# Merging the ranked lists between the top-k rounds, with token ids in their own DRAM table

**Profile.** One profiled execution on the slowest core, in us unless ns is written; L12 is line 12 of the kernel. 1 busy time (PEld: TensorE's weight loads), 2 busy tenths in 40 slices (PEclk: granted clock), 3 DMA queues, 4 the chain that ended last, 5 costly groups with the idle time before them and its releaser, 6 DMA issues. The chain is left out here.

```text
span 654.0 us, 13799 instructions
## 1 busy us (share of the span) xinstructions
PE 541.5 (83%) x4770; PEld 482.6 (74%) x4770; DVE 357.9 (55%) x1215; ACT 299.2 (46%) x745; POOL 346.7 (53%) x424
## 2 busy tenths in 40 slices
PE   4779899999999999985000699999999999989980
PEld 3578788888888888863000599999999999989870
DVE  2645449999999999999997022222222222222220
ACT  0156476777777777762002244444444444433430
POOL 3355555666665556641120756666556666655431
PEclk9869789999999999996555699999999999999995
DMA  8991000200020002002902188988989899878722
GB/s 234 359 363 60 10 17 18 91 17 18 18 82 18 18 19 81 18 18 87 324 1 49 55 238 240 253 239 245 254 231 251 239 255 241 241 216 232 206 24 24
DMA packets 79720, 91.55 MB, mean 140 GB/s; under 512 B 8453, under 2 KB 53158, under 8 KB 79654
## 3 DMA queue, kind: packets, MB, share of 16 engines
q1 hardware_dynamic: 67455, 76.88, 36.6%
q0 software_dynamic: 10752, 12.64, 11.6%
q10 hardware_dynamic: 1447, 1.18, 0.8%
HBM read 75.21 MB, written 15.47 MB: 139 GB/s over the span
## 5 line engine op out<-in xcount | busy, mean ns | idle before, releaser
L994 ACT ACTIVATE probT<-score_ps,b1T 128x128 f32<-128x128 f32 x384 | 109.8, 368 | 170.2 <-PE score_ps L1224 170.2
L1224 PE MATMUL score_ps<-xT,w 128*128 128x128 f32 x1024 | 133.2, 284 | 0.5 <-DVE xT L865 0.5
L1224 PEld LDWEIGHTS score_ps<-xT,w 128*128 128x128 f32 x1024 | 127.4, 199 | 1.5 <-DVE xT L865 0.9
L484 POOL DMA_INDIRECT out_dram<-x,meta x48 | 77.6, 1617 | 88.5 <-DVE x L882 64.6
L882 DVE TENSOR_SCALAR x<-bank,meta 128x256 f32<-128x256 f32 x48 | 23.2, 484 | 156.0 <-DMA out_dram<-x,meta 132.2
L419 POOL TENSOR_TENSOR prob<-top,prob 128x1232 f32<-128x1232 f32 x32 | 72.0, 2249 | 22.5 <-DVE top L638 22.5
L1118 PE MATMUL score_ps<-proj,probT 124*128 124x34 f32 (+2 forms) x640 | 77.7, 271 | 0.1
L1118 PEld LDWEIGHTS score_ps<-proj,probT 124*128 124x128 f32 (+1 forms) x640 | 77.2, 194 | 0.3 <-ACT probT L926 0.3
L466 POOL DMA_INDIRECT meta<-table,slot_of x48 | 47.3, 985 | 32.4 <-DMA table<-prob 18.1
L392 POOL TENSOR_SCALAR ln_var<-ln_mv 128x1 f32<-128x1 f32 (+1 forms) x40 | 9.3, 234 | 100.4 <-DVE ln_mv L669 69.6
L596 DVE MAX8 m<-work 112x8 f32<-112x256 f32 x128 | 53.6, 419 | 3.4
(11 more groups left out here) (180 smaller groups left out, 901.6 us busy)
## 6 DMA issues: line engine op xcount, KB each, us to landing
w<-in_L_ffn_W_dram SPq DMA_DIRECT2D x160, 256.0 KB, 3.8
xall<-in_L_ffn_W_dram SPq DMA_DIRECT2D x60, 256.0 KB, 3.9
proj<-in_L_ffn_W_dram SPq DMA_DIRECT2D x20, 256.0 KB, 3.8
xall<-in_x_dram SPq DMA_DIRECT2D x8, 512.0 KB, 10.3
normed<-x SPq DMA_DIRECT2D x32, 128.0 KB, 1.7
out_dram<-xall SPq DMA_DIRECT2D x8, 512.0 KB, 3.7
table<-prob ACTq DMA_DIRECT2D x2, 384.0 KB, 4.8
meta<-table,slot_of POOLq DMA_INDIRECT x48, 3.7
```

The costliest lines, as they stand in the source:

```text
L484: pool.indirect_dma_start(out_rows, bass.IndirectOffsetOnAxis(ap=meta[:, e, 0:1].bitcast(U32), axis=0), yo[:, e % 2, :], None, compute_op= ...
L994: act.activation(hT[:, e % 2, m, :], h_psum[e % 2][:, m, :], ACT.Gelu, bias=b1T[:].rearrange("p n c -> p (n c)")[:, NM * e + m:NM * e + m + 1]
L1224: mm = pe.matmul(h_psum[e % 2][:, m, :], w1[e % W][:, sl, k, c::2], xgT[:, e % 2, k, :], start=(k == 0), stop=(k == KC - 1))
```

**Starting point.**

| what | us |
|---|---|
| three executions | 662.31, 653.7, 656.21 (median 656.21) |
| the profiled execution | 655.85, span 654.0 |
| stretch 160 to 286 (126 us): attention beside top-k | DVE busy 119.38, PE 121.91, ACT 90.72, POOL 76.21 |
| stretch 296 to 330 (34 us): last steps and last group | DVE busy 33.67, PE 7.46, POOL 6.05 |
| stretch 330 to 360 (30 us): last group, merge, slots | DVE busy 24.99, PE 0.66, POOL 5.12 |
| stretch 460 to 560 (100 us): experts | PE busy 100.00, DVE 24.64, POOL 63.88 |
| issues of a gather of (id, weight) pairs (48) | 0.985 each on POOL |
| chain that ended last | DMA 35% of the span, of it scatters 34% |

**Reference program.**

```python
x = x + tanh(g_xattn) * xattn(layernorm(x), ctx)      # x: 4 x 1024 x 256, ctx: 4 x 77 x 256, 16 heads, causal
xf = layernorm(x).reshape(4096, 256)
logits = xf @ Wr.T                                    # 48 experts
vals, idx = top_k(logits.T, 128)                      # each expert takes the 128 tokens with the largest logits
w = softmax(vals, axis=-1)
xg = xf[idx]                                          # 48 x 128 x 256
h = gelu(einsum('ecd,esdm->ecsm', xg, W1) + b1)       # 4 slices of 256 x 256 per expert
y = (einsum('ecsm,esmk->ecsk', h, W2) + b2).reshape(48, 128, 256) * w[..., None]
x = x + tanh(g_ffn) * zeros_like(xf).at[idx].add(y)
```

**Change tried.** Lists are no longer merged six at a time near the end. One list is folded into a running list at a time (7 merges of 1 + 14 instructions; the last one belongs to the final merge as before, the other six, 90 instructions, are spread): four instructions of a fold in each step from step 18 to 33, three in each of the last three steps, and the rest in the last group's rounds. FIND_INDEX8 moves to right behind its own MATCH_REPLACE8. Ids are kept as integers, each piece with its offset added as it is filed, and SP stores them by group into a table `idtab`; the first six experts gather their ids from it, and their weights later. The two POOL operations on all ids at the end become one copy for seven lists during the last group and one for the eighth. The reduction of the eight slot masks over lists and the addition of the base are dropped from DVE; PE sums them with nine accumulating matmuls. PE then runs 18 matmuls of the identity with itself. The order of POOL's gathers around the first scatters is changed.

```diff
-META = 9
-AHEAD = 6
-LEAD = 3
+META = 7
+EARLY = 5
+WARM = 18
+JUMP = 6
+FIRST = 6
+FOLD = 1 + 2 * SORT
...
-                pool.tensor_copy(lidx_by_step[:, q:q + 1, :], i8[:, v:v + 1].rearrange("p a r w -> p a (r w)")
-                                 ).then_inc(s["filed"], 1)
+                pool.tensor_scalar(ids_by_step[:, q:q + 1, :], i8[:, v:v + 1].rearrange("p a r w -> p a (r w)"),
+                                   listbase[:, q // LT:q // LT + 1], None, ALU.add).then_inc(s["filed"], 1)
...
-            pool.tensor_tensor(ids_f, lidx[:], listbase[:].rearrange("p (l a) -> p l a", a=1)
-                               .broadcast_to([LP, NG, CAP]), ALU.add).then_inc(s["ids_done"], 1)
-            pool.wait_ge(s["ids_done"], 1)
-            pool.tensor_copy(tab[:, :, :, 0].bitcast(U32), ids_f).then_inc(s["ids_done"], 1)
+            def table_ids(a, b):
+
+                pool.wait_ge(s["filed"], 2 * LT * b + 4)
+                pool.tensor_copy(tab[:, a:b, :, 0].bitcast(U32), ids[:, a:b, :]).then_inc(s["tab_ids"], 1)
+
+            pool.wait_ge(s["pt_ps"], len(GROUPS) * NT)
+            table_ids(0, NG - 1)
...
+            table_ids(NG - 1, NG)
...
-            for e in range(LEAD):
-                gather_meta(e)
-            for e in range(AHEAD):
-                gather_tokens(e)
-                if e + LEAD < META:
-                    gather_meta(e + LEAD)
+            for e in range(3):
+                gather_ids(e)
+            for e in range(4):
+                gather_tokens(e)
+                if e + 3 < FIRST:
+                    gather_ids(e + 3)
+            pool.wait_ge(s["table_stored"], 32)
+            gather_meta(0)
+            gather_tokens(4)
+            gather_meta(1)
             pool.wait_ge(s["out_stored"], 16 * 2 * B)
...
+            def fold(n=1):
+
+
+                for i in range(folded[0], min(folded[0] + n, FOLD * (NG - 2))):
+                    l, stage, part = 1 + i // FOLD, (i % FOLD + 1) // 2, (i % FOLD + 1) % 2
+                    a, b = folds[(stage + 1) % 2], folds[stage % 2]
+                    if stage == 0:
+                        dve.wait_ge(s["filed"], 2 * LT * (l + 1) + 4)
+                    if i and (stage == 0 or part == 0):
+                        dve.wait_ge(s["premerge"], i)
+                    if stage == 0:
+                        ins = dve.tensor_tensor(b, a if l > 1 else lval[:, 0, :], lval[:, l, ::-1], ALU.max)
+                    else:
+                        ins = compare(dve, a, b, 1, CAP >> stage, part)
+                    ins.then_inc(s["premerge"], 1)
+                    folded[0] += 1
...
             def step(k):
                 q, at = k - PICK, (k - PICK) % LT
-                picking = k >= PICK
+                picking, folding = k >= PICK, k > PICK + 2 * LT
                 if there(k, SLAG):
                     tops(k - SLAG)
                 if picking:
                     if at == 0:
                         load_logits(q // LT)
                     most_of(q, at, 0)
+                    if folding:
+                        fold()
                     take_out(q, at, 0)
+                    places_of(q, at, 0)
                     most_of(q, at, 1)
-                    places_of(q, at, -1)
+                    if folding:
+                        fold()
                     take_out(q, at, 1)
-                    places_of(q, at, 0)
+                    places_of(q, at, 1)
                     most_of(q, at, 2)
...
+                if folding:
+                    fold()
                 if picking:
-                    places_of(q, at, 2)
+                    take_out(q, at, 3)
                 if there(k, OLAG):
                     second_aggr(k - OLAG)
                 if picking:
-                    take_out(q, at, 3)
+                    places_of(q, at, 3)
+                if folding:
+                    fold()
...
-            then(dve.tensor_reduce(place, above.rearrange("p l c -> p c l"), AX.X, ALU.add))
-            then(dve.tensor_tensor(place, place, base_f, ALU.add))
...
-            pe.wait_ge(s["merge"], MERGE_PLACE)
-            pe.matmul(bank[0][:, 0:E], place, both[:], start=True, stop=True).then_inc(s["turn"], 1)
+            pe.wait_ge(s["consts"], C_MERGE)
+            pe.matmul(bank[0][:, 0:E], base_f, both[:], start=True, stop=False)
+            for g in range(NG):
+                pe.wait_ge(s["merge"], MERGE_CUTS + g + 1)
+                mm = pe.matmul(bank[0][:, 0:E], above[:, g, :], both[:], start=False, stop=(g + 1 == NG))
+            mm.then_inc(s["turn"], 1)
+            for _ in range(WARM):
+                pe.matmul(bank[3][:, 0:P], ident[:], ident[:], start=True, stop=True)
```

More of the change, by code:

```diff
@@ L72 @@
 PICK = GLAG + LT
-META = 9
-AHEAD = 6
-LEAD = 3
-ORDERING = list(enumerate((level, stage, part) for level in range(3) for stage in range(SORT + 1)
-                          for part in range(2 if stage or level == 1 else 1)))
+META = 7
[4 more added lines that the diff above has]
+FOLD = 1 + 2 * SORT
 V_CTX = 1 + KC
@@ L94 @@
 A_KEYS = A_GATE + HR
-MERGE_LIM, MERGE_SUM, MERGE_PLACE = 21, 39, 58
+MERGE_LIM, MERGE_SUM, MERGE_CUTS = 21, 39, 48
 def chunk(i):
@@ L137, in build @@
     table = nc.dram_tensor("table", [E * NL * CAP, 2], F32, kind="Internal").ap()
+    idtab = nc.dram_tensor("idtab", [E * NL * CAP, 1], U32, kind="Internal").ap()
     out_rows = out.rearrange("b n d -> (b n) d")
@@ L147, in build @@
             o_ready s_out p_sub oT_ps oT_sb y_ps x1_ready stat2 aggr2 var2 rstd2 x2_ready x2T_ps x2T_sb lg_ps lg_sb
-            loaded eight places taken filed out_stored premerge ids_done merge exp_done turn table_stored slots_ready
+            loaded eight places taken filed out_stored premerge tab_ids ids_stored merge exp_done turn table_stored slots_ready
             xg_ps xg_sb h_ps h_act y2_ps yT_sb back_ps yo_ready scattered""".split()
@@ L154, in build @@
         meta_in = [ctx.enter_context(nc.semaphore(f"meta_in{i}")) for i in range(W)]
+        first_in = [ctx.enter_context(nc.semaphore(f"first_in{i}")) for i in range(FIRST)]
         xg_in = [ctx.enter_context(nc.semaphore(f"xg_in{i}")) for i in range(XG)]
@@ L219, in build @@
         lval = sb("lval", [LP, NG, CAP])
-        lidx = sb("lidx", [LP, NG, CAP], BF16)
+        ids = sb("ids", [LP, NG, CAP], U32)
+        first = sb("first", [P, FIRST], U32)
         logit_by_group = logit[:].rearrange("p (h c) -> p h c", h=GB)
-        lval_by_step, lidx_by_step = (a[:].rearrange("p g (s w) -> p (g s) w", s=LT) for a in (lval, lidx))
+        lval_by_step, ids_by_step = (a[:].rearrange("p g (s w) -> p (g s) w", s=LT) for a in (lval, ids))
         w1 = [sb(f"w1_{i}", [P, S, KC, M])[:] for i in range(KEPT)]
@@ L245, in build @@
         late = probT[0:LP].rearrange("p a q t -> p (a q t)")
-        ids_f = late[:, 0:NG * CAP].rearrange("p (l c) -> p l c", l=NG)
-        slot_i, base_i, slot_f, base_f = (late[:, NG * CAP + i * CAP:NG * CAP + (i + 1) * CAP] for i in range(4))
+        slot_i, base_i, slot_f, base_f = (late[:, i * CAP:(i + 1) * CAP] for i in range(4))
         both = sb("both", [LP, E])
@@ L265, in build @@
         above, at_least, vexp = (take(NG * CAP).rearrange("p (l c) -> p l c", l=NG) for _ in range(3))
-        ahead_a, ahead_b = take(3 * CAP), take(3 * CAP)
+        folds = take(CAP), take(CAP)
         sort_a, sort_b = take(CAP), take(CAP)
-        lower, expo, place = take(CAP)[0:E], take(CAP)[0:E], take(CAP)
+        lower, expo = take(CAP)[0:E], take(CAP)[0:E]
         best = sort_a[0:E]
@@ L303, in store_normed @@
                 sp.wait_ge(s["x2_ready"], 8 * b + 2 * j + u + 1)
-                sp.dma_start(normed[one((8 * b + j + 4 * u) * P, P)], x2[:, u, :]).then_inc(x2_stored[u], 16)
+                sp.dma_start(normed[(8 * b + j + 4 * u) * P:(8 * b + j + 4 * u + 1) * P], x2[:, u, :]).then_inc(x2_stored[u], 16)
             for dst, src, sem in ((wk, Wk, "wk_in"), (None, None, "ctx_in"), (wv, Wv, "wv_in"), (wq, Wq, "wts_in"),
@@ L317, in _, with store_ids @@
                 load_w2(e)
-            with sp.Fori(0, B) as b:
-                with sp.Fori(0, 4) as j:
+            def store_ids(g):
+                sp.wait_ge(s["filed"], 2 * LT * (g + 1) + 4)
+                rows = idtab.rearrange("(e b u h c) w -> b h u e (c w)", e=E, b=B, u=2, h=GB)[g // GB][g % GB]
+                for half in range(2):
+                    sp.dma_start(rows[half], ids[G2 * half:G2 * half + E, g, :]).then_inc(s["ids_stored"], 16)
+            for b in range(B):
+                for j in range(4):
                     store_normed(b, j, 0)
                     store_normed(b, j, 1)
+                    t = 8 * b + 2 * j
+                    if t % LT == 2 and t >= PICK + 1:
+                        store_ids((t - PICK - 1) // LT)
                 for u in range(2):
-                    sp.dma_start(out[one(b, 1)][0][u * HALF:(u + 1) * HALF].rearrange("(j p) d -> p j d", p=P),
```

(112 more changed lines are left out.)

**Forecast.** DVE was taken to bound the kernel from step 9 to the last tile. The terms summed as 656 + 34 - 11 = 679 us; the forecast was 678 us, 8 times in 10 between 658 and 690.

**Outcome.** New time over old: 1.0379, so slower.

The kernel after takes 681.64 us (median of 4 runs, 677.84 to 682.71), the kernel before, timed beside it, 654.96 us. The ratio is 1.0379, with a 95% interval from 1.0301 to 1.0456: slower, by some 27 us. The profiled execution took 681.57 us, its span is 679.8 us, 25.8 us more than before.

The account below looks back on a forecast made before the run.

Parts of the forecast that it names:

- DVE bounds the steps: From step 9 to the last tile: a step takes 7.80 us, DVE's waits are almost nil, added work is paid in full.
- The collision: First fold of each of 16 steps, behind the first MAX8: stands about 1.6 us beside POOL's subtraction.
- Folds without the collision: Four fold instructions in each of 16 steps: about 0.8 us, filling some 0.3 us of bubbles; 0.5 us a step.
- The sum of the steps: The 16 steps with four fold instructions each: 2.1 us a step, +34 us.
- The rival, that the subtraction does not hold this instruction up: Folds beside POOL's subtraction: only 0.5 us a step (+8), time about 653 us; no chance of its own given.
- The last three steps: Last three steps: some merging taken away, -2 us.
- The last group: Last group: about 14 pair halves of 0.19 us taken away, -2.5 us.
- the merge with the slots: Final merge: collision at its start, the 1.87 us reduction and the addition behind it taken away, together -4 us.
- The start of the experts: Ahead of the first scatter: two fewer POOL gathers, earlier PE clock, no wait for the pair table, -2.5 us.
- The scatters only shift with their start: From the first scatter on: scatters run one behind another and only shift with their start.

**Why the prediction was right.**

The main cause: in 15 of the 16 steps that got four instructions of a fold (the merge of one more list into the running one), and whose length VectorE (DVE) sets, the first of the four, a VectorE maximum or minimum of two operands in SBUF, is issued while GpSimd runs a 2.25 us subtraction on SBUF, and stands until that ends, 1.78 to 2.23 us instead of 0.21 to 0.28. With the two early folds of each step moved behind the end of that subtraction, and nothing else altered, the kernel took 654.63 us, the same as before (ratio 1.0018 [0.9972, 1.0064]) and not 681.64; with the early folds moved and one extra two-operand instruction at the early place it took 680.5 us; with a one-operand instruction there instead, 653.03 us. These are the three variants spoken of below. The forecast was 678 us and slower by over 2%; measured were 681.64 us and a ratio of 1.0379 [1.0301, 1.0456].

- **DVE bounds the steps, so that what is put in is paid in full.** Right. An extra instruction of 2.07 us on average lengthened the step by 1.80 us, from 8.22 to 10.01; the rest of it fell into a bubble. An extra one of 0.20 us lengthened nothing (8.25 us without it, 8.22 with it): a gap of 0.1 to 0.2 us stands between MAX8 and MATCH_REPLACE8 there anyway.
- **The collision, put at 1.6 us a step.** Right in kind, and near in size: the step averages 9.79 us with the early folds and 8.25 us with them moved, 1.54 us. It had been read from the merge of the kernel before, where a pair of the same instructions took 1.95 us in place of 0.37 and ended as GpSimd did. That the size came out so near is in part luck: the 1.6 us was read from a step that begins with a copy of the logits, as one step in four does, and there the fold takes 1.78 us; in the others it begins 0.16 to 0.17 us into the subtraction and takes 2.16 us, and some 0.3 us of that falls into the bubble. The Trainium skill, SBUF — State Buffer, section "Who interferes with whom", states that a DVE instruction with two SBUF inputs contends with a GpSimd instruction that reads SBUF, and that `tensor_reduce` never does on trn2. The pair of runs agrees with both: a median of 2160 ns for the one and 201 ns for the other, at one place in the kernel. They differ in the operation too, so that the number of operands alone decides is not shown by a run.
- **Folds without the collision, put at 0.5 us a step.** Near: 8.25 against 7.86 us before, 0.39 us.
- **The sum of the steps, +34 us.** A little high. From the first TENSOR_REDUCE of the folding steps to the end of the sixteenth (the first MAX8 of the step behind it) it is 125.84 us before and 157.36 after: +31.5 us, 1.97 a step and not 2.1. In the sixteenth step, 10.52 us long against 7.96 before, the first fold does not collide: it begins a new list and waits 2.15 us for GpSimd to file that list, which GpSimd does behind the subtraction. When the first folding step began, the kernel after was 1.2 us ahead (165.80 against 167.01 us); in the variants that moment lies between 165.77 and 167.63, so this lead is not shown to be the change's.
- **The rival, that the subtraction does not hold this instruction up (653 us).** Refuted: the extra two-operand instruction stood 16 times out of 16 beside the subtraction (1778 ns at least, where 0.2 us is its undisturbed time). Another, that moving FIND_INDEX8 behind its MATCH_REPLACE8 lengthens the step, fell by the traces: in the nine top-k steps without folds the kernel after took 70.52 us, the kernel before 71.22.
- **The last three steps, put at -2 us.** Too much. From the first MAX8 of the first of them to the last group it is 19.81 us before and 19.08 after, -0.7 us; in the variants 18.71 to 19.06. Part of what was taken from DVE there turned into waiting for PE: 1.0 to 1.2 us in the kernel after and the three variants, none before. With the folds moved the longest of these waits is the bracket of this line:

```profile
304.87 0.26 DVE L678 RECIPROCAL den<-score_ps 128x16 f32<-128x16 f32 x1 [0.98 <-PE score_ps L1148]
```

- **The last group (-2.5) and the merge with the slots (-4).** High, by 1.4 us in sum: from the last group's first instruction to the slots 44.63 us before, 39.55 after, -5.1. The last group gave 1.9, the undisturbed merge 2.0. The removed reduction of 1.87 us and its addition gave only 1.1, because PE's sum ends well behind the masks: the eight masks are done at 379.84, and the sixteen matmul instructions that begin at 378.11, at a granted clock of 0.50 (1.2 GHz), take 3.65 us.
- **The start of the experts (-2.5).** Near: from the slots to the first scatter 21.80 us before, 18.88 after. In the variants, whose code is the same there, it was 18.84, 18.91 and 20.43, so the gain is 1.4 to 3.0 us. Of its three causes the earlier clock shows: PE's granted clock was 1.00 (2.4 GHz) from 387 us on, 5 us behind the slots, and in the kernel before from 371 on, 14 us behind them. In the variant with 20.43 us it was 1.00 from 361 to 367, while PE worked only 1.36 us of the last four, and 0.50 (1.2 GHz) again from 369 to 371. What the two gathers fewer and the wait for the pair table gave was not measured apart.
- **The scatters only shift with their start.** Wrong, by 4.2 us in these two profiles: from the first scatter to the end of the span 274.91 us before, 279.13 after. The step that failed is that only what stands ahead of the first scatter was counted. Three gathers of pairs now stand between the first scatter and the second, where there was one, and GpSimd issues them one by one. The chain that ended last, in the kernel after (start, us, piece):

```profile
400.67 1.65 POOL out_dram L511
402.32 0.30 issue
402.63 1.00 POOL meta L490
403.63 0.30 issue
403.93 0.95 POOL meta L490
404.89 0.30 issue
405.19 0.95 POOL meta L490
...
407.00 0.95 POOL x2T L503
407.95 0.31 issue
408.26 1.63 POOL out_dram L511
```

  The first interval between scatters is 7.59 us, before 6.04; in the three variants it was 7.49 to 7.77, so this 1.5 us belongs to the change. The other 46 intervals average 5.72 us after and 5.66 before, but 5.57 to 5.68 in the three variants, so the remaining 2.7 us are not shown to be the change's.

The terms balance for the two profiled executions: -1.2 (ahead of the folding steps) +31.5 (the sixteen steps) -0.7 (last three steps) -5.1 (last group, merge, slots) -2.9 (to the first scatter) +4.2 (scatters) = +25.8 us, the difference of the spans. The steps came out 3.7 us below the +34 that was forecast (30.3, with the lead), and what lies behind them at -4.5 us in place of about -11, 6.5 us above it. The two errors partly cancel in the total; that 678 us lies within 4 us of the measured time is in so far luck. The side and the cause are not.

**What to carry to other kernels.**

Before an instruction is put into the gaps of a busy VectorE, look at what GpSimd runs at that moment: one with two operands in SBUF stood for whatever was left of GpSimd's operation (2.16 us for 0.21 us of work), one with a single operand did not. The same four folds a step, with the early two placed later, cost 0.39 us a step in place of 1.93. A first hint stood in the profile of before: among the compare-and-swap instructions of one line the longest took 1802 ns and the shortest 207 ns, and a GpSimd instruction ended where the longest did.

**What was not expected.**

With the early folds moved, and the collision so taken away, the change still gains next to nothing: the ratio to the kernel before is 1.0018 [0.9972, 1.0064], and 0.9944 [0.9898, 0.9989] with the one-operand instruction added. In the profile of the first of these runs the steps bring the last group to 319.03 us, 6.4 us later than before, and the shorter last group and merge give back 5.1 us: work that was moved out of the tail costs about as much in the steps; DVE is the busiest engine in both.
